# Second convolution: 24 of 36 rounds as full-height products in one run, the third tap on row halves around it

**Trace summary.** How to read it: one execution, slowest core, us unless ns; L and a number is a source line. 1 busy time by engine, 2 the same in 40 slices (tenths; PEclk the granted TensorE clock), 3 DMA queues, 4 the chain that set the end, 5 groups by cost and what they waited for, 6 DMA issues and landing times.

```text
span 2067.6 us, 61916 instructions
## 1 busy us (share of the span) xinstructions
PE 2014.8 (97%) x23818; PEld 1237.0 (60%) x23818; DVE 1817.8 (88%) x2502; ACT 1088.2 (53%) x3087; POOL 20.4 (1%) x28
## 2 busy tenths in 40 slices
PE   4799999999999999999999999999999999999998
PEld 3565665665665665665656665665666655655654
DVE  5699889989899889889889899899898899899886
ACT  4455455455455455455455455455455455455432
POOL 3000000000000000000000000000000000000000
PEclk8899999999999999999999999999999999999999
DMA  8455555554565554554555554554555554554542
GB/s 180 114 169 142 167 164 142 168 164 142 161 172 141 167 167 139 168 166 140 167 162 147 165 167 141 166 167 141 165 168 141 167 168 140 166 168 140 159 141 88
DMA packets 286054, 320.89 MB, mean 155 GB/s; under 512 B 87802, under 2 KB 220218, under 8 KB 279482
## 3 DMA queue, kind: packets, MB, share of 16 engines
q1 hardware_dynamic: 284814, 319.68, 53.9%
q10 hardware_dynamic: 1168, 0.24, 0.1%
HBM read 150.23 MB, written 33.82 MB: 89 GB/s over the span
## 4 chain that ended last, share of the span: by engine, by line
PE 96%; DVE 2%; ACT 1%; issue 1%; DMA 1%; ACTq 0%; DVEq 0%
PE conv_banks L514 32%; PE conv_banks L474 16%; PE conv_banks L539 13%; PE side_banks L539 13%; PE side_banks L455 6%; PE side_banks L434 4%; PE conv_banks L414 3%; PE side_banks L443 3%; PE side_banks L465 3%; PE side_banks L426 2%; DMA bias<-b 1%; PE conv_banks L455 0%; ACT prob L774 0%; DVE work L1048 0%; DVE prob L943 0%
## 5 line engine op out<-in xcount | busy, mean ns | idle before, releaser
L514 PE MATMUL conv_banks<-dodd,w3f 128*64 128x512 f32 (+1 forms) x1592 | 483.6, 580 | 6.4 <-DVE work L1015 4.7
L514 PE MATMUL conv_banks<-deven,w3f 128*64 128x512 f32 (+1 forms) x1592 | 483.5, 580 | 0.0
L774 ACT ACTIVATE prob<-side_banks,negmax 128x100 f32<-128x100 f32 x1024 | 345.2, 379 | 169.5 <-DVE negmax L932 169.5
L474 PE MATMUL conv_banks<-dt,w1f 128*64 128x256 f32 (+2 forms) x4128 | 378.4, 378 | 0.0
L474 PEld LDWEIGHTS conv_banks<-dt,w1f 128*64 128x64 f32 (+1 forms) x4128 | 233.9, 135 | 121.9 <-issue 43.0
L514 PEld LDWEIGHTS conv_banks<-dodd,w3f 128*64 128x64 f32 x1592 | 146.3, 137 | 236.5 <-issue 216.8
L774 ACT ACTIVATION_READ_ACCUMULATOR prob<-side_banks,negmax 128x1 f32 x1024 | 248.1, 242 | 0.0
L514 PEld LDWEIGHTS conv_banks<-deven,w3f 128*64 128x64 f32 x1592 | 150.5, 137 | 141.2 <-issue 137.8
L786 ACT COPY rq<-conv_banks 128x512 f32<-128x512 f32 x128 | 69.0, 592 | 299.7 <-PE conv_banks L414 299.7
L1048 DVE TENSOR_TENSOR work<-side_banks,work 128x1024 f32<-128x1024 f32 (+1 forms) x130 | 154.4, 1233 | 80.3 <-PE side_banks L539 80.3
L791 ACT COPY probt<-side_banks 100x1024 f32<-100x1024 f32 x128 | 129.9, 1017 | 155.5 <-PE side_banks L443 155.5
(11 more groups left out here) (109 smaller groups left out, 3282.8 us busy)
## 6 DMA issues: line engine op xcount, KB each, us to landing
xk<-x_keys SPq DMA_DIRECT2D x64, 800.0 KB
xc<-x_bands SPq DMA_DIRECT2D x63, 650.0 KB, 4.9
xr<-x_bands SPq DMA_DIRECT2D x260, 128.0 KB, 2.9
dodd<-dodd SPq DMA_DIRECT2D x65, 512.0 KB, 5.7
out<-work SPq DMA_DIRECT2D x64, 512.0 KB, 4.2
dt<-dt SPq DMA_DIRECT2D x65, 256.0 KB, 4.9
deven<-deven SPq DMA_DIRECT2D x65, 256.0 KB, 6.2
duh<-duh SPq DMA_DIRECT2D x65, 256.0 KB, 2.3
```

The lines of the kernel that those rows point to most:

```text
L474: mm = nc.tensor.matmul(bank[(LOWER, UPPER)[o], n * 256 + lo * 64:n * 256 + hi * 64], w1f[i][rows, m, s, o * C:o * C + C], dt[rows, lo + s ...
L514: mm = nc.tensor.matmul(bank[rows, lo_ * 128:hi_ * 128], w3f[:, m, s, odd * C:odd * C + C], source[:, lo_ + s // 2:hi_ + s // 2, m], start ...
L774: last = nc.scalar.activation(prob[:, g, a], score_banks[g // 2][:, g % 2, a * KEYS:(a + 1) * KEYS], ACT.Exp, bias=negmax[:, g, a:a + 1], ...
```

**Old kernel.**

- time, median of 3 executions: 2067.95 us (2067.3 to 2069.97)
- profiled execution, its own time: 2069.45 us
- its span in the profile: 2067.6 us
- granted TensorE clock, mean of the span: 0.991
- PE busy: 2014.8 us (97%), 23818 instructions
- PE weight loads busy: 1237.0 us (60%), 23818 instructions
- DVE busy: 1817.8 us (88%)
- ACT busy: 1088.2 us (53%)
- chain that ended last: PE 96%; L539, the products of the second convolution, 13% in conv_banks and 13% in side_banks
- PE waits, the longest sums: 9.6 us for prob (4 times), 8.6 us for a constant (once), 4.7 us for work (5 times)

**Task.**

```python
scores = jnp.einsum('bhwke,bhwe->bhwk', k, q) * mask
alpha = jax.nn.softmax(scores, axis=-1)
attn = jnp.einsum('bhwk,bhwke->bhwe', alpha, v)
t = x + attn
t_in = t
t = jax.nn.relu(_conv(t, ff1_kernel, ff1_bias))
t = jax.nn.relu(_conv(t, ff2_kernel, ff2_bias))   # 64 -> 128 channels
t = jax.nn.relu(_conv(t, ff3_kernel, ff3_bias))
return t_in + t
```

**Modification.** In the steps of k 1 and 2 (60 of the 64 steps of a full band), the products that fill both row halves are issued as one product over all 128 partitions instead of two over 64. What is left, the third tap, stays on row halves, an ODD product beside an EVEN one. The order is: row halves of tiles 0 and 1, full height for tiles 0 to 3, row halves of tiles 2 and 3. A step has 12 rounds of the first kind, with two products each, and 24 of the second with one each. The waits ahead of a tile are the same; the one for du_low of tile 0, and the turn behind tile 0's first part, come after fewer rounds. The steps of k 0 and the last one are as before.

```diff
@@ -541,7 +541,7 @@
                                           d[rows, lo + s:hi + s, STREAMS[j]], start=start, stop=stop)
                 return mm
 
-            def begin2(G, k, j, b, att):
+            def await_tile2(G, j, b, att):
 
                 if j == 0:
                     pe.wait_ge(act_read, act_reads(G, CONV3))
@@ -557,6 +557,39 @@
                         if att == MIX:
                             pe.wait_ge(y_ready, b * 2 + 4)
                     pe.wait_ge(du_high, G * 2 + 2)
+
+            def row_halves2(G, k, j, first, ahead=None):
+
+                if not first:
+                    pe.wait_ge(half_done, G * 8 + (2 * j + 2))
+                for w, d in ((w2h, duh), (w2l, duh), (w2h, dul)):
+                    if d is dul:
+                        if first:
+                            pe.wait_ge(du_low, G * 2 + (j // 2 + 1))
+                        if ahead:
+                            ahead()
+                    odd = tap2(k, ODD, j, UPPER, 0, w, d, first and w is w2h and d is duh, not first and d is dul)
+                    even = tap2(k, EVEN, j, LOWER, 1, w, d, first and w is w2h and d is duh, not first and d is dul)
+                done = half_done if first else tile_done
+                odd.then_inc(done, 1)
+                even.then_inc(done, 1)
+
+            def all_rows2(G, k, j, first):
+
+                if not first:
+                    pe.wait_ge(half_done, G * 8 + (2 * j + 2))
+                for w, d in ((w2h, duh), (w2l, duh), (w2h, dul)):
+                    if first and d is dul:
+                        pe.wait_ge(du_low, G * 2 + (j // 2 + 1))
+                    odd = tap2(k, ODD, j, FULL, 1, w, d, first and w is w2h and d is duh, not first and d is dul)
+                    even = tap2(k, EVEN, j, FULL, 0, w, d, first and w is w2h and d is duh, not first and d is dul)
+                done = half_done if first else tile_done
+                odd.then_inc(done, 1)
+                even.then_inc(done, 1)
+
+            def begin2(G, k, j, b, att):
+
+                await_tile2(G, j, b, att)
                 for s in range(2):
                     for w in (w2h, w2l):
                         tap2(k, EVEN, j, LOWER, 1 - s, w, duh, s == 0 and w is w2h, False)
@@ -735,20 +768,35 @@
                 conv3_tile(G, k, 3, (lambda: await_turn(b, 0)) if att == ASK else None)
                 if att == ASK:
                     turn(b + 2, 0)
-                begin2(G, k, 0, b, att)
-                go_on2(G, k, 0, (lambda: await_turn(b, 1)) if att == ASK else None)
-                if att == ASK:
-                    turn(b + 2, 1)
-                begin2(G, k, 1, b, att)
-                go_on2(G, k, 1)
-                end2(G, k, 0)
-                end2(G, k, 1)
-                begin2(G, k, 2, b, att)
-                go_on2(G, k, 2)
-                begin2(G, k, 3, b, att)
-                go_on2(G, k, 3)
-                end2(G, k, 2)
-                end2(G, k, 3, lambda: await_next(G, b, att))
+                if k in (0, DRAIN):
+                    begin2(G, k, 0, b, att)
+                    go_on2(G, k, 0, (lambda: await_turn(b, 1)) if att == ASK else None)
+                    if att == ASK:
+                        turn(b + 2, 1)
+                    begin2(G, k, 1, b, att)
+                    go_on2(G, k, 1)
+                    end2(G, k, 0)
+                    end2(G, k, 1)
+                    begin2(G, k, 2, b, att)
+                    go_on2(G, k, 2)
+                    begin2(G, k, 3, b, att)
+                    go_on2(G, k, 3)
+                    end2(G, k, 2)
+                    end2(G, k, 3, lambda: await_next(G, b, att))
+                else:
+                    await_tile2(G, 0, b, att)
+                    row_halves2(G, k, 0, True, (lambda: await_turn(b, 1)) if att == ASK else None)
+                    if att == ASK:
+                        turn(b + 2, 1)
+                    await_tile2(G, 1, b, att)
+                    row_halves2(G, k, 1, True)
+                    all_rows2(G, k, 0, False)
+                    all_rows2(G, k, 1, False)
+                    await_tile2(G, 2, b, att)
+                    all_rows2(G, k, 2, True)
+                    all_rows2(G, k, 3, True)
+                    row_halves2(G, k, 2, False)
+                    row_halves2(G, k, 3, False, lambda: await_next(G, b, att))
 
             def pair(g0, last=False):
                 step(g0 + 1, 1, g0 + 2, ASK)
```

**After the run.** Run time went up by 1.2%.

| | before | after |
|---|---|---|
| time, median | 2068.59 us (2067.3 to 2069.97) | 2094.89 us (2092.19 to 2096.79) |
| profiled execution, its own time | 2069.45 us | 2096.79 us |
| its span | 2067.6 us | 2095.0 us |
| granted TensorE clock, mean | 0.991 | 0.989 |
| PE busy, instructions | 2014.8 us, 23818 | 2041.0 us, 22378 |

The change makes the kernel slower, by a ratio of 1.0122 (95% interval 1.0107 to 1.0137), or 26.3 us.

The account below looks back on a forecast made before the run. TensorE was taken to bound the kernel where the change acts. Full-height rounds save 26 us, two new switches per step cost 16 us, so net 10 us are gained: 2058 us, range 2044 to 2082 us.

Parts of the forecast that it names:

- TensorE bounds the kernel, and its array work stays the same: Second convolution's chain: 96% TensorE, its pieces end to end without a wait; 36 rounds of 512 columns per step, unchanged.
- 24 full-height rounds at 0.215 us instead of 0.2333 save 26 us: Second convolution: 24 rounds at the faster pace save 0.44 us per step, 26 us in 60 steps.
- the weight loads, two of 128 columns per row-half round: Reason claimed for the 0.018 us per round: a row-half round has two such loads, a full-height round needs one.
- The 0.215 us was read from the third convolution: Third convolution's f32 records, alternating between column halves of all 128 rows: 2.58 us for 12, 0.215 us each.
- Two switches cost 0.18 to 0.32 us per step, taken as 0.27, 16 us: Changes from row halves to full height and back, two new ones per step, lose 16 us in 60 steps.
- The earlier waits for dul: Waits for dul and prob, which come earlier in the new order, should find both ready; no size given.
- The strongest way to the other side: Full-height rounds: 128-column loads hide less well, rounds stay 0.2333 us, switches alone bring about 2084 us; slower, chance 0.26.

**Why the prediction was wrong.**

The main cause of the measured 26.3 us is the two new switches of TensorE between products over 64 rows and products over 128 rows in each of 60 steps. With two more switches per step and the same products, the kernel took 2117.8 us, 22.9 us over the changed kernel, which is 0.191 us for a switch. At that price the change's own two cost 22.9 us. The chain of waits says the same: the second convolution went from 8.50 to 8.89 us in a step, 23.4 us in all. Another 1.5 us are three waits of 0.5 us in the last three changed steps, where tile 1's first product now comes before VectorE has read the third convolution's banks. The remaining 1.4 us are within what the executions of one kernel differ by with their granted clock at the end: after the change, 2092.2 and 2093.6 us at a mean of 0.992, and 2096.2 and 2096.8 us at 0.989. That the change causes them isn't shown.

Point by point:

- **TensorE bounds the kernel, and its array work stays the same.** Right. Each step still has 36 rounds of 512 columns (a round is a pair of products over 64 rows, or one over 128), and the 23.4 us lost in the second convolution's chain are most of the 26.3 us lost by the kernel.
- **24 full-height rounds at 0.215 us instead of 0.2333 save 26 us.** This is the step that failed. A full-height fp32r product of 512 columns takes 0.2333 us, just as a pair of row halves does: 20 of them lie in 4.67 us. Of the forecast 26 us, none came.
- **The reason given was the weight loads, two of 128 columns per row-half round.** Wrong. Cutting 16 of the 24 full-height products into halves, each with its own load, doubled their loads, and the kernel took 2091.6 us in one execution, no more than the 2094.9 us without the cut. Using 96 of 128 weight columns in 16 products shortened their loads from 188 to 161 ns and brought 4.2 us, where 17 were due if the loads made the difference to 0.215 us. With the full-height products in bf16 they ran 0.216 us apart, and the kernel took 2062.8 us. So the pace hangs on the fp32r operands; whether on the weights or on the data wasn't separated. Layout and values of the data hardly matter: 512 columns of a weight tile in one stretch, the same in four pieces, and zeros gave 2084.9 to 2086.0 us, all some 9 us below the changed kernel.
- **The 0.215 us was read from the third convolution.** This reading was the weak spot, for two reasons. Its operands are f32, and the only fp32r rows in the trace before showed 0.2333 us. And its 12 records in 2.58 us aren't 0.215 us apart. They start two at a time, on two halves of the array's columns, and one pair starts 0.43 us behind the other, as these lines of the kernel before show (start, us, what). Five records of dodd and one of deven start in the three pairs from 1010.98 to 1011.84, the next pair follows at 1012.26 and 1012.27. Half of 0.43 us is the pace of no product there.

```profile
1010.98 1.45 PE L514 MATMUL conv_banks<-dodd,w3f 128*64 128x512 f32 x5
1011.84 0.59 PE L514 MATMUL conv_banks<-deven,w3f 128*64 128x512 f32 x1
1012.26 0.59 PE L514 MATMUL conv_banks<-dodd,w3f 128*64 128x512 f32 x1
1012.27 1.45 PE L514 MATMUL conv_banks<-deven,w3f 128*64 128x512 f32 x5
```

- **Two switches cost 0.18 to 0.32 us per step, taken as 0.27, 16 us.** That switches cost time was right, the size too small: they cost 0.38 us, 23 us in all, outside the range given. The row of the trace before that was used shows how far the next start is put off (0.32 us instead of 0.233), and that is half of it. The other half, 0.10 us, comes one round later, with a load that wasn't hidden. It shrank to 0.08 us when the load there shrank from 188 to 161 ns, and to 0.01 us at 98 ns. The trace of before had the like behind each turn (the transposes of L443), where a pair that should have taken 0.233 us took 0.31:

```profile
1014.12 0.48 PE L539 MATMUL conv_banks<-duh,w2h 64*128 64x512 f32 x2
1014.43 0.39 PE L539 MATMUL conv_banks<-duh,w2l 64*128 64x512 f32 x2
```

- **The earlier waits for dul (the low part of the input) and prob (the scaled probabilities) find both ready.** Right. With the new order alone and all products on row halves the kernel took 2069.8 us, a ratio of 1.0005 (0.9995 to 1.0014). A wait that wasn't thought of did grow, the one for VectorE's reads of the third convolution's banks, by 1.5 us in the last three changed steps. VectorE had its slack only in the steps before them.
- **The strongest way to the other side, with a chance of 0.26 for slower: full-height rounds also at 0.2333 us, and the switches alone, 2084 us.** This is what happened, with the switches at 23 us instead of 16. Its mechanism, a load that hides less well inside the run, is not what holds the rounds at 0.2333 us, as the products of half the columns show. Its chance of 0.26 was too low: no row of the kernel before showed an fp32r round below 0.2333 us.

The Trainium skill bears on two of these points. Its page "TensorEngine Tiling (Array Packing)", section "Tiling Modes", says that "Changing tiling mode (not just tile) drains the TensorE". The traces here agree that such a change costs time, 0.19 us with fp32r loads of 128 columns. The page "TensorE: Matmul & The Clock Gate", section "Back-to-back issue gap", gives N / 2.4 + 2.5 ns as the gap of an isolated product at the full clock, by which 512 columns are estimated at 215.8 ns. The bf16 products here agree with 0.216 us, but the fp32r products take 0.2333 us, and the measurement decides.

**What to carry to other kernels.**

Count the changes between row-half and full-height products before merging pairs into full-height ones: a merged fp32r product saved no array time here, and each change cost a delayed start and an unhidden weight load. Take the pace of a product only from rows with the same element type; the 0.216 us of bf16 was not reached with fp32r. Look at the starts one by one before a stretch is divided by its records, since two records may start together. When products change places, look at every wait between them, in the last steps too. A saving that needs a rate no row of the kernel shows deserves a small chance.

**What the runs showed of the hardware.**

- A switch between row-half and full-height products has two parts: about 0.09 us until the next product starts, and then about 0.10 us in the first round behind it. The second shrank with the load at that switch: 0.08 us at 161 ns (fp32r, 96 columns), and about 0.01 us at 98 ns (bf16, 128 columns), against 188 ns for 128 columns in fp32r.
- fp32r products of 512 columns run 0.2333 us apart on 64-row pairs and over 128 rows alike. They ran 0.228 us apart when they streamed a constant tile, whether weights or zeros, and 0.231 us apart in the run with 96 output columns in two of three products. Cut into 256 columns, four took 0.455 us, which is 0.228 us for 512 columns. These last 6 ns stay unexplained.
- f32 products over 128 rows and 64 columns left records of 512 columns that started in pairs, one pair 0.43 us behind the other.
- Two weight loads of 188 ns each fit behind 0.228 us of streaming (the products cut to 256 columns) without slowing it. A load's recorded length is no measure of the room that it takes inside a run of products of one form.
